# All four chunks of the attention output in one group, with the probabilities transposed in place

### What is the reference?

```python
h = jnp.maximum(_layernorm(x, axis=-1), 0.0)
x = x + _L0_gnn_ref(h, adj, weight, wq, wk)        # softmax of relu(q k^T) * (adj != 0) over axis 1, times h W
h = jnp.maximum(_layernorm(x, axis=-1), 0.0)
x = x + _L1_gnn_ref(h, adj, Wq, bq, Wk, bk, Wv, bv, Wo, bo)

# the second layer, 16 heads of 32
q, k, v = heads(x @ Wq + bq), heads(x @ Wk + bk), heads(x @ Wv + bv)
scores = jnp.einsum('bhqd,bhkd->bhqk', q, k) * scale
scores = jnp.where(mask[:, None] == 0, -jnp.inf, scores)
attn = jax.nn.softmax(scores, axis=-1)
out = jnp.einsum('bhqk,bhkd->bhqd', attn, v)
return merged_heads(out) @ Wo + bo
```

### What does the change do?

The probabilities get one buffer for each of the 8 units, and ScalarE writes a unit's transpose back over the unit itself, so `probsT` is gone. For a pair that is not the last one, `probs_v` of the first half no longer stands between the transpositions of units 4 and 5, but behind the first scores of the next pair, right ahead of `probs_v` of the second half; the splits of its result (`att_hi` on ScalarE, `att_lo` on VectorE) move along. The masking of units 0 to 3 of a pair now waits for the first half's `probs_v` of the pair before, and that of units 4 to 7 for the second half's. GpSimd's addition of the bias bo to the residual waits, in the pairs where it is prepared, for the split of the following pair's hT0.

```diff
-        probs = sb("probs", [P, SLOTS, HC, P])
...
-        probsT = sb("probsT", [P, SLOTS, HC, P])
+        probs = sb("probs", [P, UNITS, HC, P])
...
 # gpsimd
-            def add_bo(n, parity):
+            def add_bo(n, parity, ahead):
                 wait(pool, xn1_ready, n, 2, 2)
+                if ahead:
+                    wait(pool, hT0_split, n, 1, 2)
...
-                    add_bo(g + 1, 1 - parity)
+                    add_bo(g + 1, 1 - parity, prev and more2)
 # scalar
             def copy_probsT(g, u):
-                if u == SLOTS:
-                    wait(act, pv_done, g, 2, 1)
                 wait(act, tr_done, g, UNITS, u + 1)
-                nc.scalar.activation(probsT[:, u % SLOTS]..., banks[:, tr_bank[u]],
+                nc.scalar.activation(probs[:, u]..., banks[:, tr_bank[u]],
...
                 if prev:
+                    att_hi(g - 1, 0)
                     att_hi(g - 1, 1)
                 exp_scores(g, 0)
...
                 copy_probsT(g, 7)
                 if more:
-                    att_hi(g, 0)
                     place_qk(n, 2)
 # vector
-                wait(dve, tr_done, g, UNITS, u + 1 - SLOTS)
+                wait(dve, pv_done, g, 2, u // SLOTS - 1)
...
                 row_max(g, 1)
                 if prev:
+                    att_lo(g - 1, 0)
                     att_lo(g - 1, 1)
...
-                att_lo(g, 0)
+                if not more:
+                    att_lo(g, 0)
 # tensor
                 scores(g, 0, more)
                 if prev:
+                    probs_v(g - 1, 0)
                     probs_v(g - 1, 1)
...
                 transpose_probs(g, 4, more)
-                probs_v(g, 0)
+                if not more:
+                    probs_v(g, 0)
                 transpose_probs(g, 5, more)
                 transpose_probs(g, 6, more)
```

More of the change, by code:

```diff
@@ L94, in graph_layers_kernel @@
         kT = sb("kT", [P, C, PAIR, P])
-        probs = sb("probs", [P, SLOTS, HC, P])
-        nmax = sb("nmax", [P, SLOTS, HC])
-        sums = sb("sums", [P, SLOTS, HC])
-        rsums = sb("rsums", [P, SLOTS, HC])
-        probsT = sb("probsT", [P, SLOTS, HC, P])
+        probs = sb("probs", [P, UNITS, HC, P])
+        nmax = sb("nmax", [P, UNITS, HC])
+        sums = sb("sums", [P, UNITS, HC])
+        rsums = sb("rsums", [P, UNITS, HC])
         attT_hi = sb("attT_hi", [P, C, PAIR, P], F32R)
@@ L202, in wait @@
                 eng.wait_ge(semaphore, value)
-        wq0T_sb = probs[:].rearrange("p s h k -> p s (h k)")
-        wk0T_sb = probsT[:].rearrange("p s h k -> p s (h k)")
+        wq0T_sb = probs[:, 0:SLOTS].rearrange("p s h k -> p s (h k)")
+        wk0T_sb = probs[:, SLOTS:UNITS].rearrange("p s h k -> p s (h k)")
         stage = [wq0T_sb, wk0T_sb, xs[:].rearrange("p a b d -> p (a b) d")]
@@ L350, in _ @@
             pool.wait_ge(bias_in, 16 * 4)
-            add_bo(0, 0)
+            add_bo(0, 0, False)
             def step(g, parity, prev, more, more2):
@@ L438, in exp_scores @@
             def exp_scores(g, u):
-                s = u % SLOTS
                 wait(act, max_ready, g, UNITS, u + 1)
                 for j in range(HC):
-                    last = nc.scalar.activation(probs[:, s, j], probs[:, s, j], ACT.Exp,
-                                                bias=nmax[:, s, j:j + 1], accum_out=sums[:, s, j:j + 1])
+                    last = nc.scalar.activation(probs[:, u, j], probs[:, u, j], ACT.Exp,
+                                                bias=nmax[:, u, j:j + 1], accum_out=sums[:, u, j:j + 1])
                 last.then_inc(exp_ready, 1)
             def copy_probsT(g, u):
-                if u == SLOTS:
-                    wait(act, pv_done, g, 2, 1)
                 wait(act, tr_done, g, UNITS, u + 1)
-                nc.scalar.activation(probsT[:, u % SLOTS].rearrange("p h q -> p (h q)"), banks[:, tr_bank[u]],
+                nc.scalar.activation(probs[:, u].rearrange("p h q -> p (h q)"), banks[:, tr_bank[u]],
                                      ACT.Copy).then_inc(probsT_ready, 1)
@@ L634, in mask_scores @@
             def mask_scores(g, parity, u):
-                s, i = u % SLOTS, u % SLOTS
+                i = u % SLOTS
                 b = u % PAIR
                 wait(dve, score_done, g, 2, u // SLOTS + 1)
-                wait(dve, tr_done, g, UNITS, u + 1 - SLOTS)
+                wait(dve, pv_done, g, 2, u // SLOTS - 1)
                 mask_b = mask_add[:, parity, b:b + 1].to_broadcast([P, HC, P])
-                nc.vector.scalar_tensor_tensor(probs[:, s], banks[:, 0:HC, i * P:(i + 1) * P],
+                nc.vector.scalar_tensor_tensor(probs[:, u], banks[:, 0:HC, i * P:(i + 1) * P],
                                                SCALE, mask_b, ALU.mult, ALU.add).then_inc(score_masked, 1)
             def row_max(g, u):
-                s = u % SLOTS
                 wait(dve, score_masked, g, UNITS, u + 1)
-                nc.vector.tensor_reduce(nmax[:, s], probs[:, s], AXIS.X, ALU.max,
+                nc.vector.tensor_reduce(nmax[:, u], probs[:, u], AXIS.X, ALU.max,
                                         negate=True).then_inc(max_ready, 1)
             def normalise(g, u):
-                s = u % SLOTS
                 wait(dve, exp_ready, g, UNITS, u + 1)
-                nc.vector.reciprocal(rsums[:, s], sums[:, s]).then_inc(rsum_ready, 1)
+                nc.vector.reciprocal(rsums[:, u], sums[:, u]).then_inc(rsum_ready, 1)
                 wait(dve, rsum_ready, g, UNITS, u + 1)
-                nc.vector.tensor_tensor(probs[:, s], probs[:, s],
-                                        rsums[:, s].rearrange("p (h a) -> p h a", a=1).to_broadcast([P, HC, P]),
+                nc.vector.tensor_tensor(probs[:, u], probs[:, u],
+                                        rsums[:, u].rearrange("p (h a) -> p h a", a=1).to_broadcast([P, HC, P]),
                                         ALU.mult).then_inc(probs_ready, 1)
@@ L951, in transpose_probs @@
                 for j in range(HC):
-                    last = nc.tensor.transpose(banks[:, tr_bank[u], chunk(j)], probs[:, u % SLOTS, j], ident[:])
+                    last = nc.tensor.transpose(banks[:, tr_bank[u], chunk(j)], probs[:, u, j], ident[:])
                 last.then_inc(tr_done, 1)
@@ L964, in probs_v @@
                                                     v[:, b, head * DH:(head + 1) * DH],
-                                                    probsT[:, i * PAIR + b, j], start=True, stop=True)
+                                                    probs[:, half * SLOTS + i * PAIR + b, j], start=True, stop=True)
                 last.then_inc(pv_done, 1)
@@ L986, in last_probs_v @@
                                                 v[:, b, head * DH:(head + 1) * DH],
-                                                probsT[:, (c * PAIR + b) % SLOTS, j], start=True, stop=True)
+                                                probs[:, c * PAIR + b, j], start=True, stop=True)
                 last.then_inc(pv_done, 1)
```

### Where does the old version spend its time?

How to read it: one execution, slowest core, us unless ns; L and a number is a source line. 1 busy time by engine, 2 the same in 40 slices (tenths; PEclk the granted TensorE clock), 3 DMA queues, 4 the chain that set the end, 5 groups by cost and what they waited for, 6 DMA issues and landing times.

```text
span 1516.9 us, 35102 instructions
## 1 busy us (share of the span) xinstructions
PE 1508.0 (99%) x12980; PEld 1316.4 (87%) x12980; DVE 1064.1 (70%) x2127; ACT 904.0 (60%) x3117; POOL 193.5 (13%) x133
## 2 busy tenths in 40 slices
PE   9999999999999999999999999999999999999998
PEld 5898888988888988889888889888898888898887
DVE  5776677676776766776767767667766677676765
ACT  4565565565665655655656656556556566565566
POOL 0011111011110011110111100111101111001100
PEclk9999999999999999999999999999999999999999
DMA  6111111111211111111112111211111111112000
GB/s 216 62 43 56 49 55 42 42 35 48 55 42 42 35 55 48 55 42 42 35 48 55 42 42 35 55 48 55 42 41 35 48 55 42 42 35 55 21 16 29
DMA packets 65349, 73.50 MB, mean 48 GB/s; under 512 B 21168, under 2 KB 37552, under 8 KB 65328
## 3 DMA queue, kind: packets, MB, share of 16 engines
q1 hardware_dynamic: 63600, 72.95, 16.3%
q10 hardware_dynamic: 1728, 0.27, 0.1%
HBM read 56.37 MB, written 16.84 MB: 48 GB/s over the span
## 4 chain that ended last, share of the span: by engine, by line
PE 97%; DVE 2%; ACT 1%; issue 0%; POOL 0%; DVEq 0%
PE banks L809 12%; PE banks L810 12%; PE banks L811 12%; PE banks L798 12%; PE banks L797 12%; PE banks L799 12%; PE banks L952 8%; PE banks L924 5%; PE banks L963 4%; PE banks L858 4%; PE banks L873 3%; PE banks L821 2%; PE banks L1009 1%; ACT probs L442 0%; DVE probs L641 0%
## 5 line engine op out<-in xcount | busy, mean ns | idle before, releaser
L442 ACT ACTIVATE probs<-probs,nmax 128x128 f32<-128x128 f32 x1024 | 396.7, 393 | 38.1 <-DVE nmax L647 38.0
L641 DVE SCALAR_TENSOR_TENSOR probs<-banks,mask_add 128x512 f32<-128x512 f32 x256 | 170.5, 687 | 122.0 <-PE banks L924 68.1
L655 DVE TENSOR_TENSOR probs<-probs,rsums 128x512 f32<-128x512 f32 x256 | 243.9, 953 | 8.7
L442 ACT ACTIVATION_READ_ACCUMULATOR probs<-probs,nmax 128x1 f32 x1024 | 196.7, 192 | 0.0
L647 DVE TENSOR_REDUCE nmax<-probs 128x4 f32<-128x512 f32 x256 | 171.2, 679 | 0.1
L451 ACT ACTIVATE probsT<-banks 128x512 f32<-128x512 f32 x256 | 144.4, 593 | 42.0 <-PE banks L952 40.3
L663 DVE SCALAR_TENSOR_TENSOR attT_lo<-banks,bv,attT_hi 128x256 fp32r<-128x256 f32 x126 | 55.1, 479 | 145.4 <-ACT attT_hi L458 145.4
L952 PE MATMUL banks<-ident,probs 128*128 128x128 f32 x1024 | 151.8, 276 | 0.3 <-DVE probs L655 0.3
L809 PE MATMUL banks<-hT_hi,wq_hi 128*128 128x256 f32 x512 | 149.4, 292 | 0.1
L329 POOL TENSOR_TENSOR rstd<-var_eps,minus_half 128x2 f32<-128x2 f32 x64 | 44.6, 696 | 811.3 <-DVE var_eps L553 811.3
L809 PE MATMUL banks<-hT_hi,m_hi 128*128 128x256 f32 x512 | 146.9, 287 | 0.8 <-DVE hT_lo L602 0.6
(11 more groups left out here) (102 smaller groups left out, 3676.7 us busy)
## 6 DMA issues: line engine op xcount, KB each, us to landing
x_in_sb<-in_x SPq DMA_DIRECT2D x32, 512.0 KB, 3.5
out_x<-xs SPq DMA_DIRECT2D x31, 512.0 KB, 3.3
xT_sb<-in_xT SPq DMA_DIRECT2D x30, 512.0 KB, 3.4
norm_row<-norm_rows SPq DMA_DIRECT2D x30, 256.0 KB, 4.3
adj_sb<-in_adj SPq DMA_DIRECT2D x32, 128.0 KB, 2.2
adjT_sb<-in_adjT SPq DMA_DIRECT2D x32, 128.0 KB, 2.2
probs<-in_L_gnn_wq SPq DMA_DIRECT2D x4, 256.0 KB, 5.9
probsT<-in_L_gnn_wk SPq DMA_DIRECT2D x4, 256.0 KB, 6.7
```

The lines of the kernel that those rows point to most:

```text
L442: last = nc.scalar.activation(probs[:, s, j], probs[:, s, j], ACT.Exp, bias=nmax[:, s, j:j + 1], accum_out=sums[:, s, j:j + 1])
L641: nc.vector.scalar_tensor_tensor(probs[:, s], banks[:, 0:HC, i * P:(i + 1) * P], SCALE, mask_b, ALU.mult, ALU.add).then_inc(score_masked, 1)
L655: nc.vector.tensor_tensor(probs[:, s], probs[:, s], rsums[:, s].rearrange("p (h a) -> p h a", a=1).to_broadcast([P, HC, P]), ALU.mult).the ...
```

### How long did it take before?

| what | value |
|---|---|
| measured time, median of 3 | 1518.39 us |
| profiled execution, its own time | 1518.69 us |
| span of its trace | 1516.9 us |
| TensorE matmul busy (PE) | 1508.0 us, 99% |
| TensorE weight loads (PEld) | 1316.4 us, 87% |
| VectorE (DVE) | 1064.1 us, 70% |
| ScalarE (ACT) | 904.0 us, 60% |
| GpSimd (POOL) | 193.5 us, 13% |
| TensorE in the chain that ended last | 97% |
| longest sum of TensorE's waits for one releaser | 1.5 us, once |

### Faster or slower?

Change in run time: -0.21%.

| | before | changed |
|---|---|---|
| median of 11 runs | 1518.38 us (1517.39 to 1518.90) | 1514.91 us (1514.26 to 1515.88) |
| ratio, 95% interval | | 0.9979 (0.9971 to 0.9987) |
| span of the profiled run | 1516.9 us | 1512.2 us |
| first scores of pair 0 to the last product's group | 54.36 to 1510.57 | 53.48 to 1505.90 |

The kernel became 3.5 us faster (0.21%). The two spans differ by 4.7 us, but 0.9 us of that lies ahead of the first scores; from there to the last group of products with wo it is 1456.21 us before and 1452.42 after, 3.8 us less. Over the profiles of this study the first scores start anywhere from 53.1 to 54.6 us, whatever the kernel.

The account below looks back on a forecast made before the run. TensorE, busy 99% of the span, was taken to set the end. From 1518.38 us, about 9 us of savings over 31 pairs, with 2 us allowed for waits, led to 1511 us, range 1506 to 1519.

Parts of the forecast that it names:

- The saving in the regrouped places: From xn1's transpositions to the next q, grouping the small products of probs_v saves about 0.3 us a pair, 9 us in 31.
- That TensorE would wait without the move of the addition: Unit 5's normalisation takes 2.89 us beside GpSimd's addition; without probs_v in between TensorE would wait; moved, it should take 0.69 us.
- The step that failed: TensorE, busy 99% of the span, sets the end; only changes in its own stream or waits newly reaching it count.
- The allowance for waits: At a step's start both attT halves come in a row, 0.88 us later, against about 1 us slack; 2 us allowed in all.
- The other side: Slack before unit 0's transposition is shorter; TensorE waits 0.5 us for units 0 and 1 in 31 pairs: 1524 us; slower, chance 0.11.

### Why was the prediction wrong in size, and right in direction?

**The main cause.** TensorE is busy 99% of the span, so the kernel gets faster by what leaves its stream. Making the four chunks' product of probabilities and values in one group, with GpSimd's addition out of the way, takes 0.277 us a pair out of the places that were regrouped, 31 × 0.277 = 8.6 us in all. The kernel gained only 3.5 us (1518.38 to 1514.91). Products that the change does not touch became slower by 0.106 us a pair, about 3.3 us, and TensorE waited 1.1 us in the second to last step and 0.5 us in the last one. 8.6 - 3.3 - 1.1 - 0.5 = 3.7 us; from the first scores to the last group the two traces differ by 3.8 us.

**What held.** The saving in the regrouped places was forecast as about 0.3 us a pair, 9 us in all, and is 0.277. It was put down to leaving the changes between transpositions and small products out of the stream, and the traces bear that out: the small products take 0.137 us less (2.022 to 1.885 us). The transpositions take 0.154 less once the stop behind them is taken off, 0.530 + 0.966 - 0.114 against 1.356 - 0.128 us. That stop is for hT1, the input of the next pair's q and k: VectorE splits it into two rounded parts, and the first product with wq waits for the first half. The prediction did not see it; it was there before and is 0.014 us longer now, so the saving does not come from it.

That TensorE would wait without the move of the addition held too: with the addition put back to its old place the kernel took 1547.12 us, and the transpositions of units 4 to 6 took 2.53 instead of 1.36 us. The split of hT1 behind the slow normalisation was then as late as before, so that from the transpositions of xn1 to the first wq product 3.40 us passed, against 3.38 before and 2.23 in the changed kernel. The addition and the normalisation both read two tiles from SBUF. Before, they started 0.04 us apart, and the normalisation ended 0.55 us behind the addition, after 2.89 us instead of 0.69. The Trainium skill (SBUF — State Buffer, "Who interferes with whom") says that a VectorE instruction with two SBUF inputs contends with a GpSimd instruction that reads SBUF; the trace agrees, with 2.89 us beside the addition and 0.69 elsewhere.

**The step that failed** is the first one: that only what changes in TensorE's own stream, or a wait that newly reaches it, counts. The sum had no term for unchanged products, and they took back 0.106 us of 0.277.
- 0.049 us lie in the products with wo, and come from where tiles lie. The larger buffers push attT, which these products load as weights, 192 bytes up in each partition. With the new buffers alone, and the old order of the work, these products took 5.656 instead of 5.608 us a pair. In the changed kernel with attT put back to its old address they took 5.600 us and the kernel 1512.47 us, 5.5 us less than the kernel before in the same comparison (1517.94 us).
- 0.057 us lie in the products with wq and wk. Behind the first twelve of them, they start 117.4 ns apart in every steady step of the kernel before. In the changed kernel they do so in 10 of 27 steps and start 118.7 ns apart in the other 17. With attT put back, 0.026 us of the 0.057 went; the rest has no cause shown.

**The allowance for waits.** 2 us were allowed, for a small wait at the transposition of unit 0 at the start of a step, since VectorE now splits both halves of attT in a row, 1.66 instead of 0.88 us. No wait came there (0.53 us before and after). The double split did reach TensorE once, elsewhere: in the last step the first product with wo waits for it, 0.5 us. About 1.1 us came from a place that the diff shows and the prediction passed over: for the last pair the addition stays at its old place, and that step took 47.30 instead of 46.20 us. With that addition moved as well it took 46.20 us, and the stretch from the first scores to the end was 0.7 us shorter. So the size of the allowance, 2 us for 1.6, is near by luck; two thirds of it came from another place.

**The other side.** Waits of 0.5 us for units 0 and 1 in each pair, which were to bring 1524 us, did not come.

**What stays open.** Why 192 bytes matter was not tried, nor whether other tiles could be placed better. With attT the two small tiles of the row sums moved too; TensorE does not read them, but nothing separates their part. What sets the pace of the products with wq and wk is open as well. With the addition moved alone, so that the stop was gone, they started 120.1 ns apart in the steady steps, and with a stop of 0.74 us put ahead of them in that same kernel 117.3 apart. So a stop can bring the faster pace. It does not secure it: in the changed kernel the stop is there and these products are still slower than in the kernel before, and 118.7 ns was seen only in kernels with the new buffers.

### What carries over to other kernels?

When one engine is busy all the time, compare the phases of its own stream by their starts, step by step, those that the change leaves alone too: here they took back more than a third of the gain, by 3 to 26 ns in groups of twelve products that take 1.4 to 2.9 us. A change in the sizes of buffers moves every tile that is allocated behind them; keep the addresses of what the busy engine reads, or measure what the new ones cost, before judging the change. When work that hid a slow neighbour is taken away, look for every place where that neighbour still stands, the first and last steps of the loop included. And compare the start of the busy engine's next work with the end of what it needs: a constant small distance in step after step is a wait, also where no view lists one.

### What did the runs show of the hardware?

- The place of tiles in SBUF changes the pace of F32R products: twelve products of 512 columns with wo took 2.787 and 2.869 us, and 2.757 and 2.843 us with attT, their weights, 192 bytes lower, the order of TensorE's work being the same.
- A long run of F32R products of 256 columns goes at 117.4, 118.7 or 120.1 ns a product. Behind a stop of 0.11 us or more it went at one of the first two in all 216 steps of these kernels; without a stop it went at 120.1 in 31 of 32.
- A wait can be missing from the view of waits: TensorE's stop of 0.11 us a pair ahead of the first wq product is seen only by its distance to the split that it needs, 0.05 us in every steady step, whether that split ends 3.32 or 2.17 us behind the first transposition of xn1.
- Merging two groups of 32 small products (32 columns of weights) into one of 64 took 0.137 us out of TensorE's stream, and leaving them out from between transpositions 0.154 us.
